# Plain fp32 value products, reordered weight transposes and a mask from the comparison, in a two-layer transformer block

### What does this kernel compute?

```python
idx_scores = jnp.where(causal, idx_scores, -jnp.inf)
_, topk_idx = jax.lax.top_k(idx_scores, TOPK)             # TOPK = 128 of 256 keys
mask = topk_mask & causal
scores = jnp.where(mask[:, None], scores, -jnp.inf)
attn = jax.nn.softmax(scores, axis=-1)
out = jnp.einsum('bhqk,bhkd->bqhd', attn, v).reshape(b, s, H * VD)
return out @ o_w
...
idx = jnp.searchsorted(bounds, normalized)                # second layer: weights quantised to 4 bits
return (NF4_CODE[idx] * absmax).reshape(shape)
```

### What was edited?

Five edits. The products of the first 128 keys' values are one plain fp32 product in place of three split passes; one copy by ScalarE brings all transposed probabilities of a unit to SBUF, and the splits of probabilities and values are gone. A group's first weight transposes stand behind the scores of unit 0 and not ahead of them, the others behind the unit's transposes. The weights of the first group are split ahead of the search and not after two rounds of it. The comparison writes the mask (0 or 1), and the identity that adds it holds the large negative number. VectorE's one plane within the query products is made at the third of them.

```diff
-                nc.gpsimd.tensor_copy(c.ident_bf[:, :], c.ident[:, :]).then_inc(ident_made, 1)
+                nc.gpsimd.tensor_scalar(c.neg_ident[:, :], c.ident[:, :], NEG, 1.0, ALU.mult, ALU.mult).then_inc(ident_made, 1)
...
         nc.vector.tensor_copy(score[:, :, :], work[:, :, :]).then_inc(self.base, 1)
+        first()
...
-        nc.vector.tensor_tensor(same[:, :, :], score[:, :, :], work[:, :, :], ALU.is_equal).then_inc(self.compared, 1)
-        dve.wait_ge(self.compared, 1)
         dve.wait_ge(self.masked, 2)
-        nc.vector.tensor_scalar(c.mask[:, :, P:], same[:, :, :], NEG, None, ALU.mult).then_inc(self.compared, 1)
+        nc.vector.tensor_tensor(c.mask[:, :, P:], score[:, :, :], work[:, :, :], ALU.is_equal).then_inc(self.compared, 1)
...
-                nc.scalar.activation(c.VH[:, :, :], c.V[:, :, :], ACT.Copy).then_inc(v_hi, 1)
...
-                dve.wait_ge(v_hi, 1)
-                nc.vector.tensor_tensor(c.VL[:, :, :], c.V[:, :, :], f32(c.VH[:, :, :]), ALU.subtract).then_inc(v_lo, 1)
...
-                        pe.matmul(out[:, 0:P + S], c.ident_bf[:, :], c.mask[:, b, :], start=True, stop=False)
+                        pe.matmul(out[:, 0:P + S], c.neg_ident[:, :], c.mask[:, b, :], start=True, stop=False)
...
-                        vh, vl, v = (x[:, 2 * b, cols] for x in (c.VH, c.VL, c.V))
-                        passes(pe, PO[:, 0:S], three(vh, vl, p0h[:, u % 2, h, :], p0l[:, u % 2, h, :]), start=h == 0,
-                               stop=False)
-                        last = pe.matmul(PO[:, P:S], c.V[:, 2 * b + 1, cols], p1[:, u % 2, h, :], start=False,
-                                         stop=h == 1)
+                        pe.matmul(PO[:, 0:S], c.V[:, 2 * b, cols], p0(u % 2, h), start=h == 0, stop=False)
+                        last = pe.matmul(PO[:, P:S], c.V[:, 2 * b + 1, cols], p1(u % 2, h), start=False, stop=h == 1)
...
+                    scores(g, 0)
                     beside.tensor_turn(pe, g, 0)
-                    scores(g, 0)
                     scores(g, 1)
...
+                        turn(g, u)
                         if u in (3, 7):
                             beside.tensor_turn(pe, g, (u + 1) // 4)
-                        turn(g, u)
...
+                        act.wait_ge(turned, n + 3)
+                        act.wait_ge(pv_done, n + 1)
+                        nc.scalar.activation(turned_p[:, u % 2, :], c.banks(4, 2)[:, 0:2 * (S + P)], ACT.Copy
+                                             ).then_inc(pt_in, 1)
                         if u in (3, 7):
                             beside.scalar_copy(act, g, (u + 1) // 4)
-                        act.wait_ge(turned, n + 3)
-                        act.wait_ge(pv_done, n + 1)
-                        nc.scalar.activation(p0h[:, u % 2, :, :].rearrange("p h s -> p (h s)"), PT0, ACT.Copy
-                                             ).then_inc(pt_hi, 1)
-                        nc.scalar.activation(p1[:, u % 2, :, :].rearrange("p h s -> p (h s)"), PT1[:, 0:2 * P], ACT.Copy
-                                             ).then_inc(pt_hi, 1)
...
-                        topk.vector(dve, lambda r: weights() if r == 1 else beside.prepare(dve, g, 1) if r == 0 else
+                        topk.vector(dve, weights, lambda r: beside.prepare(dve, g, 1) if r == 0 else
...
-                        beside.vector_planes(dve, g, product_planes(k))
+                        if k == 2:
+                            beside.vector_planes(dve, g, range(14, 15))
...
-                        dve.wait_ge(pt_hi, n * 2 + 2)
-                        flat = lambda ap: ap.rearrange("p h s -> p (h s)")
-                        nc.vector.tensor_tensor(flat(p0l[:, s, :, :]), PT0, flat(f32(p0h[:, s, :, :])), ALU.subtract
-                                                ).then_inc(pt_lo, 1)
```

More of the change, by code:

```diff
@@ L1169, in __init__ @@
         self.c = c
-        self.same, self.score, self.work = (spare.place(f"ix_{n}", at, [P, B, S]) for n, at in
-                                            (("same", 0), ("score", 2 * T), ("work", 3 * T)))
+        self.score, self.work = (spare.place(f"ix_{n}", at, [P, B, S]) for n, at in (("score", 2 * T), ("work", 3 * T)))
         self.relu = spare.place("ix_relu1", T, [P, B, S])
@@ L1176, in __init__, with vector @@
                                                                             sem("replaced"), sem("same"))
-    def vector(self, dve, between):
+    def vector(self, dve, first, between):
         c, nc = self.c, self.c.nc
-        score, work, same, max8 = self.score, self.work, self.same, self.max8
+        score, work, max8 = self.score, self.work, self.max8
         dve.wait_ge(self.base, 1)
         nc.vector.tensor_copy(score[:, :, :], work[:, :, :]).then_inc(self.base, 1)
+        first()
         dve.wait_ge(self.base, 2)
@@ L1233, in indexer @@
         score, work, base, masked = topk.score, topk.work, topk.base, topk.masked
-        w_lo, q_done, q_hi, q_lo, v_hi, v_lo = weights.lo, sem("q"), sem("q_hi"), sem("q_lo"), sem("v_hi"), sem("v_lo")
+        w_lo, q_done, q_hi, q_lo = weights.lo, sem("q"), sem("q_hi"), sem("q_lo")
         scored, relued, summed = sem("scored"), sem("relu"), sem("summed")
@@ L1295, in _ @@
                 pool.wait_ge(masked, 1)
-                nc.gpsimd.affine_select(out=c.mask[:, :, 0:P], in_=c.mask[:, :, 0:P], compare_op=ALU.is_ge, fill=NEG,
+                nc.gpsimd.affine_select(out=c.mask[:, :, 0:P], in_=c.mask[:, :, 0:P], compare_op=ALU.is_ge, fill=1.0,
                                         base=0, pattern=[[0, B], [-1, P]], channel_multiplier=1).then_inc(masked, 1)
@@ L1458, in attention0 @@
         nmax, den, rec = sb("nmax", [P, 2, 4]), sb("den", [P, 2, 4]), sb("rec", [P, 2, 4])
-        p0h, p0l, p1 = sb("p0h", [P, 2, 2, S], F32R), sb("p0l", [P, 2, 2, S], F32R), sb("p1", [P, 2, 2, P])
+        turned_p = sb("turned_p", [P, 2, 2 * (S + P)])
+        p0 = lambda s, h: turned_p[:, s, h * S:(h + 1) * S]
+        p1 = lambda s, h: turned_p[:, s, 2 * S + h * P:2 * S + (h + 1) * P]
         oh, ol = (spare.place(f"a0_{n}", at, [P, NPR, T], F32R) for n, at in (("oh", 0), ("ol", 2 * T)))
@@ L1468, in attention0 @@
         recd, recd_seen, normed = sem("recd"), sem("recd_seen"), sem("normed")
-        pt_hi, pt_lo, pv_done, o_hi, o_lo = sem("pt_hi"), sem("pt_lo"), sem("pv"), sem("o_hi"), sem("o_lo")
+        pt_in, pv_done, o_hi, o_lo = sem("pt_in"), sem("pv"), sem("o_hi"), sem("o_lo")
         projected, added, w_part = sem("projected"), sem("added"), sem("w_part")
@@ L1638, in turn @@
                     pe.wait_ge(normed, n * 4 + 4)
-                    pe.wait_ge(pt_lo, n + 1)
+                    pe.wait_ge(pt_in, n + 1)
                     s = u % 2
@@ L1648, in weigh @@
                     n, b = g * NU + u, u % B
-                    pe.wait_ge(pt_lo, n + 2)
+                    pe.wait_ge(pt_in, n + 2)
                     pe.wait_ge(o_lo, n + 2)
@@ L1663, in output @@
                     if t == 0:
-                        pe.wait_ge(pt_lo, g * NU + (NU + 1))
+                        pe.wait_ge(pt_in, g * NU + (NU + 1))
                     if t == 2:
@@ L1728, in group @@
                     if first:
-                        pe.wait_ge(topk.compared, 2)
+                        pe.wait_ge(topk.compared, 1)
+                    scores(g, 0)
                     beside.tensor_turn(pe, g, 0)
-                    scores(g, 0)
                     scores(g, 1)
@@ L1754, in _ @@
                 act.sem_inc(exped, 8)
+                act.sem_inc(pt_in, 1)
                 topk.last_relu(act)
@@ L1872, in _ @@
                 dve.sem_inc(recd, 2)
-                dve.sem_inc(pt_lo, 1)
                 dve.sem_inc(o_lo, 2)
@@ L2673, in macaron @@
             w1h, w1l = split("f1")
-            c.ident_bf = sb(ctx, "ident_bf", [P, P], BF16)
+            c.neg_ident = sb(ctx, "neg_ident", [P, P], BF16)
             with ExitStack() as l0:
@@ L2679, in macaron @@
                 c.V = sb(l0, "V", [P, TT, 192])
-                c.VH, c.VL = sb(l0, "VH", [P, TT, 192], F32R), sb(l0, "VL", [P, TT, 192], F32R)
                 c.IW, c.mask = sb(l0, "IW", [P, TT, IDX_H]), sb(l0, "mask", [P, B, P + S], BF16)
```

### What did one profiled run look like?

One profiled execution on the slowest core, in us unless ns is written; L12 is line 12 of the kernel. 1 busy time (PEld: TensorE's weight loads), 2 busy tenths in 40 slices (PEclk: granted clock), 3 DMA queues, 4 the chain that ended last, 5 costly groups with the idle time before them and its releaser, 6 DMA issues. The chain is left out here.

```text
span 2522.4 us, 38313 instructions
## 1 busy us (share of the span) xinstructions
PE 2343.1 (93%) x13466; PEld 1946.4 (77%) x13466; DVE 1526.5 (61%) x2964; ACT 1205.0 (48%) x2535; POOL 877.7 (35%) x1024
## 2 busy tenths in 40 slices
PE   6897789899999988997999999999999999998999
PEld 4665467666766667886898988889898988987887
DVE  7666866777667765334666566666666566666421
ACT  2553656666666633223554545445454545443311
POOL 2321743454435510040534435253534435221000
PEclk8899999999999999998999999999999999998999
DMA  3122121111011113011010010101010010001200
GB/s 107 39 67 77 67 63 56 51 59 47 21 59 51 34 51 100 1 35 42 9 39 14 1 43 9 43 9 43 9 39 13 1 43 10 9 20 53 75 17 17
DMA packets 63537, 97.40 MB, mean 39 GB/s; under 512 B 6906, under 2 KB 35322, under 8 KB 61818
## 3 DMA queue, kind: packets, MB, share of 16 engines
q1 hardware_dynamic: 53562, 77.19, 9.4%
q10 hardware_dynamic: 9792, 17.83, 2.2%
HBM read 83.20 MB, written 15.99 MB: 39 GB/s over the span
## 5 line engine op out<-in xcount | busy, mean ns | idle before, releaser
L2279 POOL TENSOR_SCALAR a_prob<-a_prob,a_rec 128x768 f32<-128x768 f32 x256 | 233.8, 913 | 586.1 <-DVE a_rec L2549 586.1
L2443 ACT ACTIVATE a_ph<-psum 128x768 fp32r<-128x768 f32 x256 | 207.9, 812 | 431.5 <-PE psum L2320 431.5
L2554 DVE TENSOR_TENSOR a_pl<-psum,a_ph 128x768 fp32r<-128x768 f32 x256 | 244.8, 956 | 117.3 <-ACT a_ph L2443 116.9
L2543 DVE TENSOR_REDUCE a_nmax<-psum 128x1 f32<-128x768 f32 x256 | 244.3, 954 | 55.2 <-PE psum L87 53.8
L87 PE MATMUL psum<-a_ph,a_vh 128*128 128x256 f32 x768 | 235.9, 307 | 10.3 <-DVE a_ol L2560 9.4
L2436 ACT ACTIVATE a_prob<-psum,a_nmax 128x768 f32<-128x768 f32 x256 | 229.9, 898 | 17.7 <-DVE a_nmax L2543 17.5
L87 PE MATMUL psum<-a_ph,a_vl 128*128 128x256 f32 x768 | 218.1, 284 | 0.0
L87 PE MATMUL psum<-a_pl,a_vh 128*128 128x256 f32 x768 | 218.1, 284 | 0.0
L2320 PE MATMUL psum<-ident,a_prob 128*128 128x128 f32 x1536 | 211.7, 274 | 5.1 <-DVE a_pl L2554 2.8
L2320 PEld LDWEIGHTS psum<-ident,a_prob 128*128 128x128 f32 x1536 | 179.1, 141 | 22.7 <-issue 9.9
L87 PE MATMUL psum<-a_kh,a_qh 128*128 128x384 f32 x512 | 173.7, 339 | 1.4 <-DVE a_ql L2568 1.4
(11 more groups left out here) (302 smaller groups left out, 6391.2 us busy)
## 6 DMA issues: line engine op xcount, KB each, us to landing
a_raw<-in_group SPq DMA_DIRECT2D x8, 2048.0 KB, 9.9
a_raw<-in_group SPq DMA_DIRECT2D x8, 1536.0 KB, 7.6
g_wl<-dequantised SPq DMA_DIRECT2D x22, 512.0 KB, 3.5
dq_v<-in_nf ACTq DMA_DIRECT2D x35, 256.0 KB, 2.7
dequantised<-dq_turned ACTq DMA_DIRECT2D x33, 256.0 KB, 2.1
a_raw_o<-in_wo SPq DMA_DIRECT2D x16, 512.0 KB, 3.6
ix_raw<-in_idx_wq SPq DMA_DIRECT2D x16, 256.0 KB, 2.7
g_wl<-dequantised SPq DMA_DIRECT2D x44, 48.0 KB, 2.6
```

The source lines that it names most:

```text
L2279: nc.gpsimd.tensor_scalar(prob[:, v % 2, :], prob[:, v % 2, :], rec[:, v % 2:v % 2 + 1], 1.0, ALU.mult, ALU.mult).then_inc(normed, 1)
L2443: nc.scalar.activation(key_tiles(ph[:, (v // 2) % 2, :, (v % 2) * P:(v % 2 + 1) * P]), turned_banks, ACT.Copy).then_inc(pt_hi, 1)
L2543: nc.vector.tensor_reduce(nmax[:, s:s + 1], c.psum[:, 2 * s:2 * s + 2, 0:HK], mybir.AxisListType.XY, ALU.max, negate=True).then_inc(maxed, 1)
L2554: nc.vector.tensor_tensor(key_tiles(pl[:, m, :, cols]), turned_banks, f32(key_tiles(ph[:, m, :, cols])), ALU.subtract).then_inc(pt_lo, 1)
```

### What were the times without the change?

| what | value |
|---|---|
| time, median of 3 runs | 2522.3 us (2520.74 to 2524.57) |
| the profiled execution: its own time | 2524.36 us |
| its span in the trace | 2522.4 us |
| granted TensorE clock, mean | 0.976 of full speed |
| TensorE busy | 2343.1 us (93%) |
| VectorE busy | 1526.5 us (61%) |
| ScalarE busy | 1205.0 us (48%) |
| GpSimd busy | 877.7 us (35%) |
| 270 to 900 us: L1974, the low part of the probabilities, VectorE | 43.6 us, 63 x 692 ns |
| 270 to 900 us: L1846 and L1848, copies of the transposed probabilities, ScalarE | 37.7 us, 63 x 599 ns; 23.9 us, 63 x 379 ns |

### What was expected?

The prediction took TensorE as the limit in the first attention (270 to 900 us). Its terms, -7 - 10.5 - 3 - 3 + 9 = -14.5 us, gave 2508 us, within 2498 to 2519 us.

### What happened to the run time?

Run time stayed within half a per cent, down by 0.47%.

| what | before | changed |
|---|---|---|
| time, median of 6 runs each | 2521.57 us (2520.55 to 2525.49) | 2510.84 us (2509.5 to 2511.7) |
| ratio, with 95% interval | 1 | 0.9953 (0.994 to 0.9966) |
| span of the profiled execution | 2522.4 us | 2509.7 us |

The change takes off 10.7 us. The two spans differ by 12.7 us. At the first product of the feed-forward that follows the first layer the traces are 9.1 us apart (967.8 and 958.7 us), and still 9.6 us at the last score product of the second attention (2292.4 and 2282.8 us); 3 us more appear within the next 15 us, in instructions that the change doesn't touch: there the granted TensorE clock was 0.51 of full speed before (2298 to 2308.3 us) and 1.00 with the change (2288.4 to 2295.7 us). The execution profiled before was also 2.8 us above its median, the changed one 0.9 us. So what the change did lies ahead of 970 us.

A forecast was written before the change was run, and what follows sets the result against it.

The forecast's parts named there:

- the first turn of each later group: First attention, seven later groups: a whole score unit in front of the first turn, longer than its wait; 7 us gained.
- the first group: First attention, first group: the mask-making multiplication (1.64 us) and the wait for the scale behind it leave the path; 3 us.
- The term for the other turns: First attention, 16 later turns: six probability transposes in front fill 0.66 us of each 1.18 us wait; 10.5 us gained.
- the one for work that VectorE is rid of: First attention: low-probability subtraction, half counted at each group's last unit (8 times), and the split of values go; 3 us gained.
- the price of the plain products: First attention, value products: plain 0.43 us against three passes' 0.36 us, 0.07 us more a head, 64 two-head units; 9 us added.
- The forecast's strongest rival: Turns: scale hangs on VectorE's place, TensorE waits as before; 7 us back against 9 us, ends 2526 us; slower: chance 0.12.
- first weights ahead of the search only reorder VectorE ... so nothing: First group, search: splitting weights earlier only reorders VectorE, as products end before the search does; no gain or loss.

### Why was the prediction right, and where it was not?

The forecast was 2508 us within 2498 to 2519 us; it came to 2510.84 us. A group is the work on four heads, in 8 units; a turn is the four transposes of one part of the second layer's scaled weights, three turns a group. Two of the forecast's five terms, 10 us of gain for the first turn of each later group and for the first group, came to 1.4 us. The term for the other turns held; the one for work that VectorE is rid of came out larger, and the price of the plain products about a third smaller. That the total was near is in part luck: 8.6 us of gain that didn't come stand against some 4 us by which these two terms were better than counted.

**What made the kernel faster: the two turns within the units stand behind the six probability transposes. Right in mechanism and size.** The forecast counted 0.66 us for each of 16 such turns, 10.5 us. With these two turns alone put back ahead, the kernel had a ratio of 1.0 (0.999 to 1.0009) to the kernel before, where the full change has 0.9953 (0.994 to 0.9966): 11.9 us of 2525.75 us. In the trace it is 1.32 us a group, 10.6 us in 8 groups. TensorE has six transposes to do that don't depend on VectorE's scale, and it does them in the 1.2 us in which it used to wait. The forecast's strongest rival, that the scale hangs on VectorE's own place and TensorE, early at the turn, would wait as long as before, is out: in unit 3 the wait is 0.96 us with the turn ahead of the transposes and 0.30 us with it behind them, and the 0.66 us between is what the transposes take.

**The plain value products: the price of TensorE was right, the net price smaller.** The forecast took 0.43 us for a plain product of 256 columns in place of 0.36 us for three rounded passes, 9 us in all. The trace shows the 0.43 us. With the split put back alone the kernel had a ratio of 0.9932 (0.9916 to 0.9949), 5.6 us faster on the same chip than the changed kernel would be, and its groups were 0.80 us shorter, 6.4 us in all. So 2.6 us to 3.4 us of the 9 us are paid back, where VectorE, rid of 0.69 us a unit, is waited for less: in the third group the wait of the turn in unit 3 is 0.30 us with the plain product and 0.53 us with the split, and a wait for the low part of an output 0.25 us and 0.46 us. The Trainium skill, page "FP8 and Floating Point Precision", section "TensorE Precision Notes", says that a true fp32 product takes four passes through the array. The 0.43 us is 3.6 times the 0.12 us of a rounded pass of as many columns, which comes near to that.

**The failed step: "the first turn gets a whole score unit in front, longer than its wait: 7 us".** The wait was filled and hardly anything won. The scores of unit 2 need a bank that the exponentials of unit 0 have read, and these hang on another chain. Here it is in the third group before, across the engines: GpSimd's last rotation of the queries, ScalarE's high part of them, its high part of the output weights, VectorE's low part of those, its maxima, the last of ScalarE's exponentials:

```profile
457.66 1.33 POOL L1576 TENSOR_TENSOR a_qf<-a_vc,a_sw 64x512 f32<-64x512 f32 x1
459.02 0.42 ACT L1771 ACTIVATE a_qh<-a_qf 128x256 fp32r<-128x256 f32 x1 [2.01 <-POOL a_qf L1576]
459.35 1.01 ACT L1810 ACTIVATE a_woh<-psum 128x1024 fp32r<-128x1024 f32 x1
460.82 1.22 DVE L1933 TENSOR_TENSOR a_wol<-psum,a_woh 128x1024 fp32r<-128x1024 f32 x1
461.95 1.94 DVE L1941 TENSOR_REDUCE a_nmax<-psum 128x2 f32<-128x256 f32 x4
464.15 0.48 ACT L1821 ACTIVATE a_prob<-psum,a_nmax 128x256 f32<-128x256 f32 x1
```

and with the change:

```profile
455.17 1.33 POOL L1573 TENSOR_TENSOR a_qf<-a_vc,a_sw 64x512 f32<-64x512 f32 x1
456.52 0.42 ACT L1766 ACTIVATE a_qh<-a_qf 128x256 fp32r<-128x256 f32 x1 [1.62 <-POOL a_qf L1573]
456.85 1.01 ACT L1805 ACTIVATE a_woh<-psum 128x1024 fp32r<-128x1024 f32 x1
458.32 1.22 DVE L1926 TENSOR_TENSOR a_wol<-psum,a_woh 128x1024 fp32r<-128x1024 f32 x1
459.46 1.01 DVE L1934 TENSOR_REDUCE a_nmax<-psum 128x2 f32<-128x256 f32 x2
461.65 0.48 ACT L1816 ACTIVATE a_prob<-psum,a_nmax 128x256 f32<-128x256 f32 x1
```

From the end of the rotation to the scores of unit 2 it is 5.87 us before (458.99 to 464.86) and 5.86 us with the change (456.50 to 462.36). TensorE's order isn't in it. Before, TensorE was busy until the exponentials were done and showed no wait; now it is early and waits 1.20 us. The same chain swallowed a gain that the forecast didn't name: the plane that VectorE makes during the query products is ready earlier, and the wait for such planes fell from 8.2 to 1.3 us. With the first turn and the plane back as before, the ratio to the kernel before was 0.9951 (0.9935 to 0.9968), and a group took 79.53 us in place of 79.32 us: both together are worth 0.2 us a group. That the chain sets the head of a group (from its product of value and output weights to the scores of unit 2) was also shown by shortening it: with the maxima of unit 0 taken ahead of the low part of the output weights the head was 1.04 us shorter, of which the units then lost 0.77 us.

**The second failed step: "first weights ahead of the search only reorder VectorE ... so nothing", and 3 us for the first group.** With the first weights ahead of the search, VectorE waits 1.71 us there for ScalarE's high parts (1.0 to 2.0 us in four other runs with this order). The search ended 2.0 us later in the trace (293.5 us in place of 291.5 us), the mask without its second step made up for it (ready at 294.7 us in place of 295.0 us), and the scores of unit 2 came 66.5 us behind the first absorption product (which folds the key weights into the query weights) as against 66.6 us: nothing won in this trace. The four other runs with this order took 64.5 to 66.1 us, and the one with the weights back inside the search 64.9 us. So, held against the one trace before, between nothing and 2 us of the 3 us came out, differently from trace to trace. That the early split makes the mask later than the late one shows in all of them (ready 56.0 to 57.6 us behind that product, and 54.9 us with the weights inside the search); what this costs the scores isn't shown.

**The rest, 3 us for work that VectorE is rid of: the gain came, and larger, but the subtraction isn't its only cause.** Without the split of the values it is 138.3 us from their copy to the first absorption product, in place of 139.5 us; with the value products split again it was 139.4 us, and 137.9 to 139.0 us in the four other runs without the split. At a group's end the last unit's value product comes 1.73 us behind the absorption for the next group, in place of 2.17 us: 0.44 us, 3.1 us in the seven groups that have a next one, of which the dearer product takes back 0.15 us each. Before, this product waited for the low part of an output (L1949), for which VectorE had time only behind the subtraction (L1974) and 1.2 us of preparing the next weights:

```profile
501.96 0.69 DVE L1974 TENSOR_TENSOR a_p0l<-psum,a_p0h 128x512 fp32r<-128x512 f32 x1 [2.31 <-ACT a_p L1848]
...
503.67 0.37 DVE L1949 TENSOR_TENSOR a_ol<-psum,a_oh 128x256 fp32r<-128x256 f32 x1
...
504.19 0.35 PE L87 MATMUL psum<-a_p0h,VH 128*128 128x256 f32 x1 [0.28 <-DVE a_ol L1949]
```

But with the value products split again it was 1.70 us, as the subtraction then starts 0.84 us ahead of the absorption and not 0.06 us, and with the two turns alone put back 1.74 us. So the order of the turns or the missing subtraction, either alone, is enough.

In sum, by the traces and the runs: -10.6 us for the turns in the units, -1.4 us for the heads, -1.2 and -3.1 us for the values' split and the groups' ends, +6.4 us for the products: -9.9 us. From the copy of the values to the end of the layer the traces are 9.6 us apart; the units of the first group gained 0.06 us there and not the 0.66 us of the others. The medians show 10.7 us with an interval of 8.6 to 15.1 us.

### What carries over to other kernels?

Work that waits for another engine is best put behind work that doesn't, in the order of the engine that waits; it gives its whole wait if the engine is the limit of that stretch, as in the units here, and nothing if a chain through other engines sets the stretch's end. So ahead of counting a wait, follow the chain of the next instruction that could wait: a limiting engine that shows no wait there may merely be late enough. And an operation moved ahead of a long chain brings along its own wait for its inputs.

### What did the hardware show that was not expected?

VectorE's plane takes 0.42 us by itself (at 459.81 us in the trace before), but 1.49 us when issued while GpSimd's product of two operands ran; it ended 0.28 us after that product (454.83 and 454.55 us), before the change:

```profile
453.05 1.50 POOL L1569 TENSOR_TENSOR a_sw<-a_sw,a_sinq 64x512 f32<-64x512 f32 x1 [1.05 <-DVE a_sw L1921]
453.34 1.49 DVE L547 TENSOR_SCALAR dq_plane_d<-dq_v 128x512 f16<-128x512 f32 x1
```

With the change the plane was issued at 438.35 us, 1.01 us into such a product, took 0.80 us and again ended 0.27 us after it (439.15 and 438.88 us). The 1.07 us by which the plane was late makes up most of the 1.17 us that TensorE waited for it before the change. The Trainium skill, page "SBUF — State Buffer", section "Who interferes with whom", says that VectorE and GpSimd share a pair of ports, and that while VectorE works in a mode that uses two ports, the one that issued first holds the pair for its whole instruction. No row shows the mode; both planes ended just behind GpSimd's product, as this would have it, though one that began only then would end 0.42 us behind it and not 0.28 us.

TensorE's clock: in the changed kernel the granted clock was 0.50 of full speed (1.2 GHz) from 294.5 to 298 us, behind a wait of 4.93 us for the mask, and the mask product took 0.50 us. With the weights back inside the search TensorE waited 1.70 us there, the clock was 1.00 (2.4 GHz) from 293 to 296 us, and the same product took 0.34 us. In the other five traces TensorE waited 3.6 to 6.3 us there, and the clock was 0.50 behind the wait too.
